# Routing chain between shared steps, shared LayerNorm statistics, and an earlier turn of z

### What is the reference?

```python
def _layernorm(x, eps=1e-5):                  # no scale, no bias
    return (x - mean(x)) / sqrt(var(x) + eps)

# block 1: two LayerNorms in a row, then causal linear attention and an MLP
xn = _layernorm(x)
z  = (xn - mean(xn)) * rsqrt(var(xn) + 1e-6)
x1 = z * ln1_scale + ln1_bias
q, k, v = x1 @ wq, x1 @ wk, x1 @ wv
num = phi(q_i) . cumsum(phi(k_j) v_j);  den = phi(q_i) . cumsum(phi(k_j))   # phi = relu + 1e-3
x2 = (num / den) @ wo + xn
y  = layer_norm(x2, ln2_scale, ln2_bias)      # z2, then y2
x3 = x2 + gelu(y @ w1 + b1) @ w2 + b2
h  = x + _layernorm(x3)

# block 2: one shared expert for all tokens, and the best of 8 routed experts for each
xm = _layernorm(h)
logits = xm @ gate_w
score = sigmoid(max(logits));  expert = argmax(logits)
shared = silu(xm @ sh_gate) * (xm @ sh_up) @ sh_down
routed = silu(xs @ rt_gate[e]) * (xs @ rt_up[e]) @ rt_down[e]   # xs = xm * score
out = h + _layernorm(shared + routed)
```

### What was edited?

Five things change.

1. z, the second of two LayerNorms in a row, is computed from the input with the first one's mean and variance: the two deviations multiply to `(var + EPS_Z)^-0.5` up to a constant, which goes into `ln1_scale`. The statistics of xn, with their GpSimd part, are gone, and VectorE writes z ahead of xn.
2. Logits come token by row straight into the bank from which they are kept: the tile of x3t is the weight side and `gw_s` the moving side. The copy to `lt` and the turn back by TensorE are gone, and the product stands after the second half's `otr`.
3. TensorE turns z2 ahead of the last two blocks of the second MLP product (`w2_part(1, range(TAIL, ...))`), no longer behind them.
4. The second shared step's input has a tile of its own (`x3_1`), loaded before the last pass. The gate products of shared steps 0 and 1 go into the last pass; the routing chain of VectorE stands behind shared step 1, and its longer part behind step 2. The experts' weights are loaded in shared steps 2 to 9, no longer from just before step 0 to step 6.
5. In the routed tiles VectorE makes the next tile's activation ahead of the output of the tile before.

```diff
+EPS_Z = EPS_OUTER * EPS_INNER / (1 + EPS_INNER)
+        x3_1 = at("x3_1", [P, KC, STEP], 72 * KB)
 @@ SyncE, after the steps
+            sp.wait_ge(s_["pe_sc"], 4 * NS)
+            sp.wait_ge(p_["xt_s"][1], 16 * (NS // 2 - 1))
+            sp.dma_start(x3_1[:, :, :].rearrange("p a n -> p (a n)"),
+                         xt_d[1:2].rearrange("a p n -> p (a n)")).then_inc(p_["sld"][1], 16)
+            sp.dma_start(sd_raw[:, :, :], shd.rearrange("(c p) n -> p c n", p=P)).then_inc(s_["sh_w"], 16)
             step(NS + 1, NS // 2, 1, False, False, True, False)
-            sh_load(1, 1)
...
-            expert_load(0)
-            def sh_step(s, par, expert, ahead=True):
-                if ahead:
+            def sh_step(s, par):
+                if s + 3 < NS:
                     hold(sp, s_["sx_lo"], s + 2)
                     sh_load(s + 3, 1 - par)
-                if expert:
-                    expert_load(s + 1)
+                if s == E:
+                    sp.wait_ge(s_["w_lo"], 6)
+                if 2 <= s < 2 + E:
+                    expert_load(s - 2)
                 sh_store(s, par)
 @@ GpSimd, in place of rsqrt("x", ...) and rsqrt("n", ...)
+            def rsqrt_x(k):
+                var = lns["x"][1][:, :, 1].rearrange("p (a u) -> p a u", a=1).to_broadcast([P, 2, 2])
+                pool.wait_ge(s_["lnx"], 8 * k + 4)
+                nc.gpsimd.tensor_tensor(ve_xz[:, :, :], var, eps_x[:, :, :], ALU.add).then_inc(s_["rs_x"], 1)
+                pool.wait_ge(s_["rs_x"], 2 * k + 1)
+                nc.gpsimd.tensor_tensor(rs_xz[:, :, :], ve_xz[:, :, :], half_x[:, :, :], ALU.pow).then_inc(s_["rs_x"], 1)
 @@ ScalarE
                 if b and not f and not m:
                     x3_hi(0, 0, 0)
+                    x3_hi(1, 0, 1, x3_1)
+                    act.wait_ge(s_["sh_w"], 48)
+                    split_hi(sd[0][:, :, :], sd_raw[:, :, :])
                     sh_up(0, 0)
 @@ VectorE, in_norm (its second set of statistics goes) and in_z
-                stats(c, "n", xn[par])
-                normalise(c, "n", z, xn[par])
+                _, mv, _, _ = lns["x"]
+                for u in range(2):
+                    c.did(nc.vector.tensor_scalar(z[:, u, :], xin[par][:, u, :], mv[:, u, 0:1], rz[:, u:u + 1],
+                                                  ALU.subtract, ALU.mult))
 @@ VectorE, step
                     if not m:
+                        x3_lo(1, 1, x3_1)
                         sh_act(0, 0)
                         sh_act_lo(0, 0, 3)
+                        split_lo(sd, sd_raw, 6)
                 if b and not f:
-                    turn_logits()
+                    if not m:
+                        x3_lo(2, 0)
                     keep_logits()
...
                     state(k, 1)
-                    if b:
-                        turn_logits()
                     if ahead and late(k, 1):
-                        ca = in_norm(ca, k + 1, 1 - par)
+                        in_z(ca, k + 1, 1 - par)
                     norm(k, 0)
                     if ahead and late(k, 1):
-                        in_z(ca, k + 1, 1 - par)
+                        in_norm(ca, k + 1, 1 - par)
                     if b:
                         keep_logits()
                     norm(k, 1)
 @@ VectorE, routing
+            sh_act(1, 1)
+            sh_act_lo(1, 1, 3)
             c = Chain(dve, s_["route"], 0, 0)
...
             do(nc.vector.tensor_tensor(r0, r1, over_e(rm), ALU.is_equal))
+            sh_mid(2, 0)
             dve.wait_ge(s_["route_pe"], 1)
...
             nc.vector.tensor_copy(eid[:, :], eid_f).then_inc(s_["eid_done"], 1)
-            sh_act(1, 1)
-            x3_lo(2, 0)
-            sh_act_lo(1, 1, 3)
+            sh_mid(3, 1)
-            with dve.Fori(1, NA // 2) as i:
+            with dve.Fori(2, NA // 2 + 1) as i:
...
                 r_att(t, 1 - n % 2)
+                r_act(t + 1, n % 2)
                 r_out(t - 1, i, j, n)
-                r_act(t + 1, n % 2)
 @@ TensorE, step
-                if f and b:
-                    w2_part(1, range(TAIL, MLP // P)).then_inc(s_["pe_w2"], 1)
                 if m:
                     ...
                     turn(two(R1), z2).then_inc(s_["pe_y2t"], 1)
+                if f and b:
+                    w2_part(1, range(TAIL, MLP // P)).then_inc(s_["pe_w2"], 1)
...
                 def logits():
                     pe.wait_ge(s_["x3t_done"], k - 1)
-                    for c in range(KC):
-                        ins = mm((R1 if m else Y)[0:E, 0:STEP], gw_s[:, c, :], x3t[par][:, c, :], start=(c == 0), stop=(c == KC - 1))
+                    for u in range(2):
+                        for c in range(KC):
+                            ins = mm(U[:, LG + u * E:LG + (u + 1) * E], x3t[par][:, c, tok(u)], gw_s[:, c, :],
+                                     start=(c == 0), stop=(c == KC - 1), skip_group_check=True)
                     ins.then_inc(s_["pe_log"], 1)
...
                 if b and not f:
                     x3_turn()
+                    if not m:
+                        sh_gate(1, 0, 1)
                     logits()
-                    logits_turn(k)
                 if f:
-                    if b:
-                        logits()
                     otr(k, 0, m)
...
                 if f and b:
                     pe.wait_ge(s_["state"], 4 * k + 3)
-                    logits_turn(k)
+                    logits()
 @@ TensorE, after the steps
+            pe.wait_ge(s_["w_lo"], 6)
+            sh_out(0, 0)
+            sh_gate(2, 1, 0)
             pe.wait_ge(s_["route"], 5)
             mm(bank[6][:, 0:NT * E], strict, hot, start=True, stop=True)
             mm(bank[6][:, NT * E:2 * NT * E], ones, hot, start=True, stop=True).then_inc(s_["route_pe"], 1)
-            sh_gate(1, 0, 1)
-            pe.wait_ge(s_["w_lo"], 6)
-            sh_out(0, 0)
-            sh_gate(2, 1, 0)
             sh_out(1, 1)
```

More of the change, by code:

```diff
@@ L148, in build @@
         erev = cs[:, C_EREV:C_EREV + E]
-        half = sb("half", [P, 2])
+        half_x = sb("half", [P, 2, 2])
+        half = half_x[:, 0, :]
+        eps_x = sb("eps_x", [P, 2, 2])
         eps_o = sb("eps_o", [P, 2])
@@ L178, in build @@
                for n in ("x", "n", "a", "y", "h")}
+        ve_xz, rs_xz = sb("ve_xz", [P, 2, 2]), sb("rs_xz", [P, 2, 2])
+        rz = rs_xz[:, 1, :]
+        lns["x"] = (lns["x"][0], lns["x"][1], lns["x"][2], rs_xz[:, 0, :])
         logit = sb("logit", [P, NT, E])
-        lt = at("lt", [P, STEP], 128 * KB)[0:E, :]
         top = xr[:, 1, 0:NT]
@@ L213, in build @@
             "c_load w_load xr_ld expanded zeroed sh_w ex_w tnum_ld "
-            "small_c pool_c x2b_done htl_done rs_x rs_n rs_a rs_y rs_h "
+            "small_c pool_c x2b_done htl_done rs_x rs_a rs_y rs_h "
             "w_hi x1x_done x1t_done qh_done y2x_done y2t_done kt_done gelu hth_done x3t_done o_done att_done "
-            "w_lo x1l_done y2l_done kl_done al_done ql_done qt_done kk_done vx_done masks state norm lnx lnn "
-            "lna lny lt_done logit_done "
-            "pe_zt pe_q pe_k pe_v pe_y2t pe_kt pe_w1 pe_x3t pe_log pe_lt pe_u pe_sc pe_av pe_otr pe_att "
+            "w_lo x1l_done y2l_done kl_done al_done ql_done qt_done kk_done vx_done masks state norm lnx ln1s "
+            "lna lny logit_done "
+            "pe_zt pe_q pe_k pe_v pe_y2t pe_kt pe_w1 pe_x3t pe_log pe_u pe_sc pe_av pe_otr pe_att "
             "pe_wo pe_w2 "
@@ L320, in step @@
                 if ahead:
-                    hold(sp, s_["lnx"], 6 * (k + 1))
+                    hold(sp, s_["lnx"], 8 * (k + 1))
                     sp.dma_start(xin[par][:, :, :], pick(xv, k + 2)).then_inc(p_["xin_ld"][par], 16)
@@ L358, in _ @@
             sh_load(0, 0)
+            sp.wait_ge(s_["pe_sc"], 4 * NS)
[3 more added lines that the diff above has]
+            sp.dma_start(sd_raw[:, :, :], shd.rearrange("(c p) n -> p c n", p=P)).then_inc(s_["sh_w"], 16)
             step(NS + 1, NS // 2, 1, False, False, True, False)
-            sp.wait_ge(s_["pe_sc"], 4 * NS)
-            sp.dma_start(sd_raw[:, :, :], shd.rearrange("(c p) n -> p c n", p=P)).then_inc(s_["sh_w"], 16)
             sp.wait_ge(s_["pe_y2t"], NS)
@@ L380, in _ @@
             sp.wait_ge(s_["pe_w2"], NS)
-            expert_load(0)
-            def sh_step(s, par, expert, ahead=True):
-                if ahead:
+            def sh_step(s, par):
+                if s + 3 < NS:
                     hold(sp, s_["sx_lo"], s + 2)
                     sh_load(s + 3, 1 - par)
-                if expert:
-                    expert_load(s + 1)
+                if s == E:
+                    sp.wait_ge(s_["w_lo"], 6)
+                if 2 <= s < 2 + E:
+                    expert_load(s - 2)
                 sh_store(s, par)
[L391 to L401, removed]
+            for s in range(NS):
+                sh_step(s, s % 2)
             sp.wait_ge(p_["rst"][0], 16 * ((NRT + 1) // 2))
@@ L410, in _ @@
```

(63 more changed lines are left out.)

### What did one profiled run look like?

The page is one execution under the profiler, slowest core; times in us unless marked ns, Lnnn a source line. Parts: engine busy times, 40 slices in busy tenths (PEclk is TensorE's granted clock), DMA queues, the critical chain, the costliest instruction groups (busy, mean ns, idle before and its releaser), DMA issues.

```text
span 1032.5 us, 19755 instructions
## 1 busy us (share of the span) xinstructions
PE 931.4 (90%) x6654; PEld 738.0 (71%) x6655; DVE 611.4 (59%) x1444; ACT 319.2 (31%) x634; POOL 369.3 (36%) x481
## 2 busy tenths in 40 slices
PE   3799998999999899999989976999999999999996
PEld 2478767777876777787677765999996655555554
DVE  5466677777677667767766536525443544554454
ACT  3143234233323423342342333435442111111110
POOL 2042332333233233323323230652003665556653
PEclk9699999999999999999999977999999999999999
DMA  6121231221213122131312114799212222222221
GB/s 173 22 42 31 83 73 31 56 59 35 67 41 71 30 54 57 33 69 41 71 21 56 49 51 163 151 199 240 65 41 87 83 90 86 83 81 81 86 82 36
DMA packets 67708, 76.72 MB, mean 74 GB/s; under 512 B 9873, under 2 KB 53586, under 8 KB 67666
## 3 DMA queue, kind: packets, MB, share of 16 engines
q1 hardware_dynamic: 59682, 55.64, 22.4%
q0 software_dynamic: 7984, 20.53, 6.9%
HBM read 45.79 MB, written 21.96 MB: 66 GB/s over the span
## 4 chain that ended last, share of the span: by engine, by line
PE 58%; DVE 14%; POOL 11%; issue 10%; ACT 4%; DMA 2%; DVEq 0%; POOLq 0%; SPq 0%; ACTq 0%
PE bank L1179 12%; PE bank L1180 11%; PE bank L1181 11%; PE bank L1203 6%; PE bank L1223 4%; PE bank L1226 4%; PE bank L1244 3%; PE bank L1486 3%; POOL x2b L485 3%; DMA x3t<-scratch_xt 2%; PE bank L1503 2%; DVE st L813 1%; POOL sx L490 1%; ACT y2t_x L574 1%; POOL hh L490 1%
## 5 line engine op out<-in xcount | busy, mean ns | idle before, releaser
L1486 PE MATMUL bank<-ew,qt 128*128 x312 | 140.6, 593 | 0.8 <-ACT qt L673 0.6
L813 DVE TENSOR_TENSOR st<-bank,cs 128x512 f32<-128x512 f32 x128 | 83.3, 683 | 37.9 <-PE bank L1203 37.9
L1179 PE MATMUL bank<-y2t_hi,w_hi 128*128 128x256 f32 x256 | 77.5, 303 | 22.0 <-DVE y2t_lo L854 22.0
L1486 PEld LDWEIGHTS bank<-ew,qt 128*128 128x128 f32 x312 | 56.3, 190 | 57.2 <-issue 57.2
L440 POOL TENSOR_TENSOR ht_lo<-ht_x,ht_hi 128x512 fp32r<-128x512 f32 x64 | 81.6, 1306 | 0.7 <-ACT ht_hi L598 0.7
L1179 PE MATMUL bank<-sx_hi,sgu_hi 128*128 128x256 f32 x256 | 75.1, 293 | 7.0 <-DVE sx_lo L972 4.9
L1503 PEld LDWEIGHTS bank<-ew,st 128*128 128x128 f32 x312 | 59.2, 190 | 25.9 <-issue 19.9
L1179 PE MATMUL bank<-w_hi,ht_hi 128*128 128x256 f32 x256 | 77.6, 303 | 0.0
L1503 PE MATMUL bank<-ew,st 128*128 x312 | 73.8, 379 | 1.5 <-DVE st L1112 1.5
L1180 PE MATMUL bank<-sx_hi,sgu_lo 128*128 128x256 f32 x256 | 74.6, 292 | 0.0
L1181 PE MATMUL bank<-sx_lo,sgu_hi 128*128 128x256 f32 x256 | 74.6, 291 | 0.0
(11 more groups left out here) (210 smaller groups left out, 2449.2 us busy)
## 6 DMA issues: line engine op xcount, KB each, us to landing
qx<-q_hl SPq DMA_DIRECT2D x128, 64.0 KB, 2.4
xin<-in_L_attn_inputs SPq DMA_DIRECT2D x16, 256.0 KB, 2.7
xr<-in_L_attn_inputs SPq DMA_DIRECT2D x16, 256.0 KB, 3.1
scratch_hy<-hh SPq DMA_DIRECT2D x16, 256.0 KB, 2.2
scratch_xn<-xm SPq DMA_DIRECT2D x16, 256.0 KB, 2.6
scratch_xt<-x3t SPq DMA_DIRECT2D x16, 256.0 KB, 3.0
x3t<-scratch_xt SPq DMA_DIRECT2D x16, 256.0 KB, 4.9
ew<-in_L_ffn_rt_gate SPq DMA_DIRECT2D x8, 512.0 KB
```

The source lines that it names most:

```text
L813: nc.vector.tensor_tensor(st[j % 4][:, :, :], (S0, S1)[j % 2][:, :].rearrange("p (h n) -> p h n", h=G), causal.rearrange("p (a n) -> p a n ...
L1179: mm(dst, a[0], b[0], start=start, stop=False)
L1486: ins = mm(bank[2 * par + a][:, :], xst[par][:, c, :], w[:, c, :], start=(c == 0), stop=(c == KC - 1))
```

### What were the times without the change?

| | before |
|---|---|
| median of 3 runs | 1031.32 us (1026.72 to 1036.73) |
| the profiled execution | 1034.5 us, its span 1032.5 us |
| mean granted clock of TensorE in it | 0.974 of full speed |
| TensorE matmul busy | 931.4 us (90%) |
| VectorE busy | 611.4 us (59%) |
| GpSimd busy | 369.3 us (36%) |
| ScalarE busy | 319.2 us (31%) |
| chain that ended last | PE 58%, DVE 14%, POOL 11%, issue 10%, ACT 4%, DMA 2% |

### What happened to the run time?

The kernel now needs 2.5% less time.

The changed kernel takes 1008.85 us (median of 4 runs, 1003.85 to 1013.14), against 1032.82 us for the kernel before (median of 4): ratio 0.9747, 95% interval 0.9699 to 0.9794, so 24 us less. The profiled execution took 1013.14 us, with a span of 1011.4 us.

A forecast was written before the change was run, and what follows sets the result against it. TensorE was taken to bound both changed stretches, with short waits in the loop and idle time and a lower clock around the routing. Gains of 25 + 13 + 3 = 41 us gave 990 us, range 972 to 1009.

The forecast's parts named there:

- 25 us in the loop: Loop passes: 2.0 us less for each of 14 full passes, 28 us, taken as 25 because of the expanded q.
- 13 around the routing: Around the routing: gate products and a down product cover nearly all of 14 us of TensorE idle time and low clock.
- 3 at the start: First pass: its shorter start gives 3 us.
- z2 turned ahead of two blocks of the MLP product: Loop, TensorE's 1.6 us wait for y2t_lo: six matmuls of about 0.12 us move into it, giving 0.7 us a pass.
- No statistics of xn: Loop, VectorE: without these 0.75 us it reaches av's second half earlier, and TensorE's 0.5 us wait a pass goes.
- The new logits: Loop, TensorE: four eight-column matmuls at about 0.5 us replace product (1.03) and turn (0.28), saving 0.8 us a pass.
- The deduction of 3 us for the expanded q: Loop: the expanded q lands shortly before the scores need it and may catch part of the earlier start; 28 becomes 25.
- Its first half: Routing: shared products ahead of and beside the chain cover TensorE's 7.5 us idle and about 4.5 us of low clock.
- The second half: From 685 to 700 us: TensorE's 2.2 us loss behind an x3t load under expert loads counted among the 14 us.
- its unlikely case: Routing chain and later expert loads keep TensorE idle, expanded q eats the loop gain: about 1024 us; within 1% 0.08.
- The routed tiles: Routed tiles, after the shared steps: counted as zero gain.

### Why was the prediction right on the side and the range, and where its sum failed?

The forecast was 990 us, 972 to 1009, from three terms: 25 us in the loop, 13 around the routing, 3 at the start. The measured gain is 24 us: the side was right, the sum was 17 us too large. That 1008.85 us lies inside the range, by 0.15 us, is luck: the runs of this kernel spread from 1003.85 to 1013.14 us.

The main cause of the measured gain is the shorter loop pass: 34.62 us against 36.16. With the routing and the shared steps in their old order and only the loop's changes kept, the pass was the same 34.63 us and the kernel took 0.9789 (0.9723 to 0.9854) of the kernel before, where the whole change has 0.9747 (0.9699 to 0.9794). A pass is measured here from one copy of k to the next.

**The loop: 2.0 us a pass forecast, 1.54 measured.**

- z2 turned ahead of two blocks of the MLP product: 0.7 us forecast. With that order alone put back, a pass was 35.35 us, so it gives 0.73. TensorE's wait for y2t_lo, the low part of the MLP's input, went from 1.6 to 0.9 us. Right.
- No statistics of xn, so that av, the divided attention, comes sooner: 0.5 us forecast, the whole wait of TensorE for av. That wait is gone from the profile, and it stays away with the turn of z2 put back and with the old logits put back. What is left of 1.54 when the two other parts are taken off is 0.44. This part was not run by itself, so the 0.44 is argued and not shown.
- The new logits: 0.8 us forecast, from a price of about 0.5 us for four matmuls of eight columns. This is the term that was mis-sized. The product takes 0.96 us in the timeline, and with the old logits put back, in form and place, a pass was 34.99 us, so the two together are worth 0.37. Eight moving columns did not make these matmuls cheap; their weights are a full tile. The rows of the weight loads have it, ns shortest, median, longest, first before, with eight columns of weights, then after, with 128, and then the loads of one pass after:

```profile
L1377 PEld LDWEIGHTS bank<-x3t,gw_s x44: 89/90/91, 186.5 to 548.7; 128*8 128x8 f32 x44
```

```profile
L1376 PEld LDWEIGHTS bank<-gw_s,x3t x96: 190/192/193, 187.6 to 568.7; 128*128 128x128 f32 x96
```

```profile
326.20 0.97 PEld L1376 LDWEIGHTS bank<-gw_s,x3t 128*128 128x128 f32 x8
```

There are eight such loads a pass, two for each fp32 matmul. They overlap: the eight take 0.97 us and one of them 0.19, so they start 0.11 us apart, and the eight matmuls, in 0.96 us, keep the same pace. This suggests that the loads set it; no run shows it by itself. The Trainium skill, "TensorE: Matmul & The Clock Gate", section "LDWEIGHTS (loading the stationary operand)", states that a weight load takes time by the columns of the stationary tile, P / 1.2 ns, which makes an estimate of 107 ns for 128 columns. The trace agrees with it as the distance from load to load (0.11 us); a single record is longer (0.19 us), and so is the one of 8 columns (0.09 us, where the formula has 7 ns).

- The deduction of 3 us for the expanded q was not needed: TensorE waited 0.2 us for it in eleven passes. Another wait took its place: the one for the masked scores grew from 6.6 to 10.8 us in eleven passes, 0.4 us a pass, and it stays with the turn of z2 put back (10.0) and with the old logits put back (10.8). What makes it stays open.

**Around the routing: 13 us forecast, 3.6 measured** from the first to the last low part of a shared step's input (139.5 to 135.9 us). Beside the kernel with the loop's changes alone, whose stretch was 142.1 us, it is 6.2. This step failed. Its first half was right: the shared steps ahead of and beside the routing chain cover it, and TensorE, busy 22.5 of 30 us at clocks of 0.73 and 0.85 before, is busy 27.1 of 30 us at full clock after. The second half took TensorE's wait for a shared step's input (x3t) near 690 us, 2.2 us before, for one that goes away with the rest. It grew to 1.44 and 4.21 us, and the granted clock behind it fell to 0.72. The forecast had named this, loads of x3t held back by the expert loads, but as part of its unlikely case only. All of the stage's transfers fall into the same 70 us: expert weights of 12 MB, step inputs, results, the routing table. The same steps packed closer ask for them sooner: the load of one input took 20.16 us. The late inputs are not new: in the kernel before, the load behind the 2.2 us took 16.08 us,

```profile
680.78 16.08 DMA x3t<-scratch_xt
```

and ScalarE, which reads the inputs first, waited 15.3 us for them (640 to 725 us), where it waits 19.3 us after (640 to 692 us).

Two runs show that this is where the gain went. With the expert weights issued two transfers a step over twelve steps, ScalarE's waits for step inputs fell from 19.3 to 4.5 us, but the shared stretch only from 135.9 to 134.9 us, because now VectorE stood 11.7 us in its queue for the routing table. With VectorE's use of the table two steps later as well, TensorE was busy 103 of 103 us from 637 us on, the stretch was 127.5 us, and the kernel took 996.71 us where the changed one took 1004.22 beside it, with a stretch of 135.0. From 139.5 to 127.5 is 12 us: nearly what was forecast, once TensorE waits for no transfer. The weights were not spread in the old order, so how much of the 12 us spreading would give there is not shown. The Trainium skill, "DMA: Bandwidth & Descriptors", section "Issuing engines are not separate DMA queues", states that transfers of all issuing engines run on the same 16 DMA engines and interleave. The trace agrees as far as it goes: while the DMA share was 1.00 to 1.06 (645 to 707 us), SyncE's input of 256 KB took 20.16 us, where a load of that size took 2.7 us in the loop (median), and GpSimd's table of 39 KB took 10.4 us.

**The start: 3 us forecast, 2.8 measured** to the first copy of k. In the profile it is lost again in the first pass, which took 41.7 us (37.9 before). With only the loop's changes the same code took 36.5 us there, and in a second traced execution of the changed kernel it took 41.8; why stays open.

The routed tiles were counted as zero and gave -0.5 us: the earlier activation, which was not run alone, frees nothing that TensorE waits for; its wait for the routed activations (st) went from 1.5 to 3.5 us over all tiles. The last tile's product, at a granted clock of 0.57, costs 1.3 us more at the end, which the forecast did not have.

### What carries over to other kernels?

When an order of work is packed closer, list what the closer steps fetch from memory, and when: the wait of 2 us for a load in this stretch was no part of the gain but its limit, until the loads were moved too. When operands are swapped so that fewer columns stream, count the weight loads as well: here the eight of a pass take 0.97 us. And after one wait is gone, look in the queue of each engine for the next in-order wait (here the table, 11.7 us) before the trial is called a failure.

### What did the runs show of the hardware?

In the first pass the traced executions differ in the granted clock. Windows of 25 to 40 and 40 to 55 us (busy of PE, PEld, DVE, ACT, POOL, clock, DMA share, GB/s), first in the changed kernel, then in the one with expert weights spread, whose instructions are the same there:

```profile
25.00:40.00 15.00, 12.77 (x68) 7.11 (x68) 5.25 (x10) 0.60 (x1) 0.48 (x1) 0.50 0.10 23
40.00:55.00 15.00, 13.56 (x78) 10.21 (x77) 6.34 (x14) 2.84 (x5) 0.00 (x0) 0.50 0.00 0
```

```profile
25.00:40.00 15.00, 12.72 (x108) 7.25 (x108) 7.45 (x16) 1.02 (x2) 1.11 (x2) 0.77 0.08 23
40.00:55.00 15.00, 10.34 (x79) 9.27 (x75) 10.51 (x20) 5.16 (x10) 4.67 (x3) 0.94 0.13 20
```

In the first TensorE was busy 26.3 of 30 us and stayed at 1.2 GHz (0.50) for all of it; in the second it rose to 2.4 GHz within the first window. The second copy of k starts 7.5 us apart, nearly a third of the measured gain. A second traced execution of the changed kernel had 0.50 in both windows again, and five traced kernels with the same instructions there took 33.9 to 36.7 us for that pass, so the slow one may belong to the changed kernel; its cause stays open. Whether the spread of one kernel's times (1003.85 to 1013.14 us) comes from there is not shown; over those four runs the mean clock is the lower the longer the run, from 0.978 in the fastest to 0.968 in the slowest.

The sigmoid of the routing, between two silus, costs ScalarE two table loads of 1.28 us each by the trace. The Trainium skill, "ScalarE: Activation LUTs", section "What ACT_TABLE_LOAD costs", gives about 1283 ns for the load and, with a drain, about 2.66 us for a switch. The trace agrees on the load; the drain does not show, as the two loads and the sigmoid between them stand without a gap over 0.02 us from 626.20 to 629.03 us, and there the measurement decides.
